# Attention values by DMA through DRAM and a mask in place of TensorE transposes

## What was changed

v is projected with tokens on partitions (the operands of the third matmul are exchanged). ScalarE copies k and v with two instructions. SyncE stores v (64 KB) to an internal DRAM tensor, waits for it, and reads it back with eight DMAs, one for each head pair, so that partition 16e+t holds batch t and heads e and 8+e. GpSimd multiplies that by a 0/1 mask into `vbd`; this takes the place of `vtb`, the transposes and VectorE's copies. In GpSimd's order the v blocks of chunk c come ahead of the k blocks of chunk c+1. Because SyncE's queue now serves attention, 9 of the initial loads move to ScalarE's queue behind its first exp, and another 18 behind its first softmax exp.

```diff
+        v_dram = [nc.dram_tensor("v_dram" + str(i), (128, 128), F32, kind="Internal").ap() for i in range(2)]
...
# SyncE
-            sp.dma_start(w_ff[:, :, :], d["w_ff"]).then_inc(ld_w, 16)
-            load_x(3)
-            load_x(4)
...
+            for c in range(NCH):
+                par = c % 2
+                sp.wait_ge(s_v, c + 1)
+                if c >= 2:
+                    sp.wait_ge(s_vc, 128 * (c - 1))
+                sp.dma_start(v_dram[par], kv[:, par, 1, :]).then_inc(s_vd, 16)
+                sp.wait_ge(s_vd, 16 * (c + 1))
+                if c >= 2:
+                    sp.wait_ge(s_vbd, c - 1)
+                for e in range(8):
+                    sp.dma_start(v_c[16 * e:16 * e + 16, par, :, :],
+                                 v_dram[par][:, 16 * e:16 * e + 16].rearrange("(o k) x -> k o x", o=CT)).then_inc(s_vc, 16)
# GpSimd
-                if not (isinstance(c, int) and c < 2):
-                    pool.wait_ge(s_vrep, 2 * c - 2)
-                pool.tensor_tensor(vtb[:, par, :, :, :],
-                                   bc(kv[:, par, 1, :].rearrange("p (o s) -> p o s", o=CT), 2, 8),
-                                   bc(bc(kmask[:, :], 1, CT), 3, 16), ALU.mult).then_inc(s_vtb, 1)
+            def v_heads(c, par):
+
+                pool.wait_ge(s_vc, 128 * (c + 1))
+                if c >= 2:
+                    pool.wait_ge(s_pv, c - 1)
+                pool.tensor_tensor(vbd[:, par, :, :, :], bc(v_c[:, par, :, :].rearrange("p o (h e) -> p (o h) e", h=2), 2, 8),
+                                   bc(bc(vmask[:, :], 1, 2 * CT), 3, 8), ALU.mult).then_inc(s_vbd, 1)
+                pool.wait_ge(s_vbd, c + 1)
             def attention(c, par, front, back, ahead, ahead2):
+                if front:
+                    v_heads(c, par)
                 if ahead:
-                    pool.wait_ge(s_vtb, c + 1)
                     k_heads(c + 1, 1 - par)
...
# TensorE
-                for i in range(3):
-                    mm = pe.matmul(bank[4][:, 128 * i:128 * i + 128], w_qkv[:, i, :], qin[:, par, :],
-                                   start=True, stop=True)
-                mm.then_inc(s_qkv, 1)
+                for i in range(2):
+                    pe.matmul(bank[4][:, 128 * i:128 * i + 128], w_qkv[:, i, :], qin[:, par, :], start=True, stop=True)
+                pe.matmul(bank[4][:, 256:384], qin[:, par, :], w_qkv[:, 2, :], start=True, stop=True).then_inc(s_qkv, 1)
...
-                    pe.wait_ge(s_vtb, c + 1)
-                    for pos in range(CT):
-                        mm = pe.transpose(bank[pos // 4][:, 128 * (pos % 4):128 * (pos % 4) + 128],
-                                          vtb[:, par, pos, :, :], ident[:, :])
-                        if pos % 4 == 3:
-                            mm.then_inc(s_vrep, 1)
-                        if pos == 3:
-                            newton_t(n)
+                    newton_t(n)
+                    newton_x(n)
                 if back:
                     pe.wait_ge(s_ptb, 2 * c)
-                    pe.wait_ge(s_vbd, 2 * c)
-                if front:
-                    newton_x(n)
+                    pe.wait_ge(s_vbd, c)
# ScalarE: 9 loads after exp_warm (w_ff, x groups 3 and 4, c2_w, c2_b, a_ff, b_ff, bias_ff, w_rec);
# late_loads(), 18 loads, after cond_exp(0) and ahead of kv_parts(0, 0)
+            act.dma_start(w_ff[:, :, :], d["w_ff"]).then_inc(ld_w, 16)
...
             cond_exp(0)
+            late_loads()
             act.wait_ge(zeros_set, ZEROS)
             kv_parts(0, 0)
...
-                act.activation(kv[:, par, :, :], bank[4][:, 128:384], ACT.Copy).then_inc(s_kv, 1)
+                act.activation(kv[:, par, 0, :], bank[4][:, 128:256], ACT.Copy).then_inc(s_kv, 1)
+                act.activation(kv[:, par, 1, :].rearrange("p (n h e) -> p h n e", n=8, h=2),
+                               bank[4][:, 256:384].rearrange("p (h n e) -> p h n e", h=2, n=8), ACT.Copy).then_inc(s_v, 1)
# VectorE
-            def v_heads(c, par, k):
-
-                dve.wait_ge(s_vrep, 2 * c + k + 1)
-                dve.tensor_copy(vbd[:, par, 8 * k:8 * k + 8, :, :],
-                                bank[k][:, :].rearrange("p (o h e) -> p o h e", o=8, h=8)).then_inc(s_vbd, 1)
```

More of the change, by code:

```diff
@@ L68, in build @@
         kmask = sb("kmask", [128, 8])
+        vmask = sb("vmask", [128, 8])
         c2_w = sb("c2_w", [128, 3, 128])
@@ L106, in build @@
         kv = sb("kv", [128, 2, 2, CH])
-        vtb = sb("vtb", [128, 2, CT, 8, 16])
+        v_c = sb("v_c", [128, 2, CT, 16])
         vbd = sb("vbd", [128, 2, CT * 2, 8, 8])
@@ L196, in build @@
             "u_1", "u_g", "u_2", "u_w", "n_sq", "n_fro", "n_neg", "n_sum", "n_rec", "n_x0"))
-        (s_qin, s_qkv, s_kv, s_qpar, s_kbd, s_vtb, s_vrep, s_vbd, s_sc, s_pmax, s_psub, s_exp, s_psum, s_prec,
+        (s_qin, s_qkv, s_kv, s_qpar, s_kbd, s_v, s_vd, s_vc, s_vbd, s_sc, s_pmax, s_psub, s_exp, s_psum, s_prec,
          s_pt, s_ptb, s_pv, s_att, s_attt, s_attc, s_o, s_res) = (sem(n) for n in (
-             "s_qin", "s_qkv", "s_kv", "s_qpar", "s_kbd", "s_vtb", "s_vrep", "s_vbd", "s_sc", "s_pmax",
+             "s_qin", "s_qkv", "s_kv", "s_qpar", "s_kbd", "s_v", "s_vd", "s_vc", "s_vbd", "s_sc", "s_pmax",
              "s_psub", "s_exp", "s_psum", "s_prec", "s_pt", "s_ptb", "s_pv", "s_att", "s_attt", "s_attc", "s_o",
@@ L226, in _ @@
             load_x(0)
-            for dst, src in ((w_qkv[:, :, :], "w_qkv"), (kmask[:, :], "kmask"), (w_o[:, :], "w_o")):
+            for dst, src in ((w_qkv[:, :, :], "w_qkv"), (kmask[:, :], "kmask"), (w_o[:, :], "w_o"),
+                             (vmask[:, :], "vmask")):
                 sp.dma_start(dst, d[src]).then_inc(ld_att, 16)
@@ L251, in _ @@
             sp.wait_ge(stored, 16 * (NCH // 2))
-        W_LOADS, U_LOADS, ATT_LOADS, FF_LOADS, V_LOADS, L1_LOADS = 16 * 1, 16 * 2, 16 * 4, 16 * 3, 16 * 2, 16 * 18
+        W_LOADS, U_LOADS, ATT_LOADS, FF_LOADS, V_LOADS, L1_LOADS = 16 * 1, 16 * 2, 16 * 5, 16 * 3, 16 * 2, 16 * 18
         @block.gpsimd
@@ L302, in k_heads @@
                 pool.wait_ge(s_kbd, c + 1)
-                if not (isinstance(c, int) and c < 2):
-                    pool.wait_ge(s_vrep, 2 * c - 2)
-                pool.tensor_tensor(vtb[:, par, :, :, :],
-                                   bc(kv[:, par, 1, :].rearrange("p (o s) -> p o s", o=CT), 2, 8),
-                                   bc(bc(kmask[:, :], 1, CT), 3, 16), ALU.mult).then_inc(s_vtb, 1)
+            def v_heads(c, par):
[5 more added lines that the diff above has]
+                pool.wait_ge(s_vbd, c + 1)
             def attention(c, par, front, back, ahead, ahead2):
+                if front:
+                    v_heads(c, par)
                 if ahead:
-                    pool.wait_ge(s_vtb, c + 1)
                     k_heads(c + 1, 1 - par)
[L313 to L320, removed]
+                if c == 9:
+                    split_recurrent()
+                if c == 10:
+                    inner_weights()
+                if c == 11:
+                    split_biases()
             pool.wait_ge(ld_att, ATT_LOADS)
@@ L409, in qkv @@
                     pe.wait_ge(s_qpar, 2 * c)
-                for i in range(3):
-                    mm = pe.matmul(bank[4][:, 128 * i:128 * i + 128], w_qkv[:, i, :], qin[:, par, :],
-                                   start=True, stop=True)
-                mm.then_inc(s_qkv, 1)
+                for i in range(2):
+                    pe.matmul(bank[4][:, 128 * i:128 * i + 128], w_qkv[:, i, :], qin[:, par, :], start=True, stop=True)
+                pe.matmul(bank[4][:, 256:384], qin[:, par, :], w_qkv[:, 2, :], start=True, stop=True).then_inc(s_qkv, 1)
             def ff_logits(t):
                 pe.wait_ge(s_res, NCH // NT * (t + 1))
-                if t == 0:
-                    pe.wait_ge(s_vbd, 2 * NCH)
                 if t >= 1:
@@ L465, in attention @@
                 if front:
-                    if back:
-                        pe.wait_ge(s_vbd, 2 * c)
-                    pe.wait_ge(s_vtb, c + 1)
-                    for pos in range(CT):
-                        mm = pe.transpose(bank[pos // 4][:, 128 * (pos % 4):128 * (pos % 4) + 128],
-                                          vtb[:, par, pos, :, :], ident[:, :])
-                        if pos % 4 == 3:
-                            mm.then_inc(s_vrep, 1)
-                        if pos == 3:
-                            newton_t(n)
+                    newton_t(n)
+                    newton_x(n)
                 if back:
                     pe.wait_ge(s_ptb, 2 * c)
-                    pe.wait_ge(s_vbd, 2 * c)
-                if front:
-                    newton_x(n)
+                    pe.wait_ge(s_vbd, c)
                 if c >= 2:
@@ L731, in _, with late_loads @@
             act.activation(exp_warm[:, :], ones[:, 0:1], ACT.Exp)
+            act.dma_start(w_ff[:, :, :], d["w_ff"]).then_inc(ld_w, 16)
+            for g in (3, 4):
```

(25 more changed lines are left out.)

## The program it belongs to

```python
qkv = einsum('sbe,fe->sbf', query, in_proj_weight).reshape(seq_len, bsz, H, 3, head_dim)
q, k, v = qkv[..., 0, :], qkv[..., 1, :], qkv[..., 2, :]
scores = einsum('sbhd,tbhd->bhst', q, k) * scaling     # s, t: the 16 batches; b: the position
probs  = softmax(scores, axis=-1)
attn   = einsum('bhst,tbhd->sbhd', probs, v).reshape(seq_len, bsz, embed_dim)
x = x + einsum('sbe,fe->sbf', attn, out_weight)
# then: a quantized feed-forward layer, an RNN, a complex scan with the inverse of V, a GRU, a small feed-forward layer
```

## Baseline

| | |
|---|---|
| median of 3 runs | 501.78 us (500.64 to 502.36) |
| profiled execution | 501.09 us, span 499.3 us |
| mean granted TensorE clock over the span | 0.673 of full |
| PE busy | 431.8 us (86%) |
| DVE busy | 348.4 us (70%) |
| ACT busy | 248.7 us (50%) |
| POOL (GpSimd) busy | 70.9 us (14%), of which kbd 30.8 and vtb 31.2 |
| first and last score matmul (L449) start | 12.4 us, 121.1 us |
| first k/v copy on ACT (L763) starts | 8.72 us |
| PE busy, 60 to 90 us | 27.54 of 30 us, granted clock 1.00 |

### Its profile

How to read it: one execution, slowest core, us unless ns; L and a number is a source line. 1 busy time by engine, 2 the same in 40 slices (tenths; PEclk the granted TensorE clock), 3 DMA queues, 4 the chain that set the end, 5 groups by cost and what they waited for, 6 DMA issues and landing times.

```text
span 499.3 us, 13266 instructions
## 1 busy us (share of the span) xinstructions
PE 431.8 (86%) x4530; PEld 317.1 (64%) x4530; DVE 348.4 (70%) x1883; ACT 248.7 (50%) x1207; POOL 70.9 (14%) x53
## 2 busy tenths in 40 slices
PE   5798989996989985888997998998998998997765
PEld 3586778884634454776676676676676776665432
DVE  4667657569422677888788788788788788788441
ACT  2323333331234655556656756755755756643534
POOL 4345655985000000000000000000000000000000
PEclk9989999999599996555555555555555555555556
DMA  8100000000000000000000000000000000000000
GB/s 232 36 2 1 3 1 1 4 1 1 2 0 1 1 1 2 2 2 2 2 1 13 1 1 12 0 0 11 0 0 11 0 0 12 1 2 13 1 0 21
DMA packets 6098, 4.98 MB, mean 10 GB/s; under 512 B 2370, under 2 KB 5380, under 8 KB 6052
## 3 DMA queue, kind: packets, MB, share of 16 engines
q1 hardware_dynamic: 5476, 4.17, 3.0%
q10 hardware_dynamic: 576, 0.21, 0.2%
HBM read 3.33 MB, written 1.05 MB: 9 GB/s over the span
## 4 chain that ended last, share of the span: by engine, by line
PE 57%; DVE 31%; ACT 6%; issue 4%; DMA 0%; DVEq 0%; ACTq 0%
PE psum L624 7%; PE psum L586 5%; PE psum L595 5%; PE psum L493 5%; PE psum L613 4%; PE psum L535 3%; PE psum L526 2%; DVE rh_hi L1266 2%; ACT g_r L834 2%; DVE rh_lo L1279 2%; DVE s_all L1255 2%; PE psum L403 2%; PE psum L711 2%; DVE hg_lo L1330 2%; DVE hg_hi L1326 2%
## 5 line engine op out<-in xcount | busy, mean ns | idle before, releaser
L592 PEld LDWEIGHTS psum<-hg_hi,w_lo 128*128 128x128 f16 x254 | 27.5, 108 | 52.7 <-DVE hg_hi L1326 47.0
L834 ACT ACTIVATE g_r<-psum 128x16 f32<-128x16 f32 x128 | 23.5, 184 | 74.1 <-PE psum L596 73.1
L592 PE MATMUL psum<-hg_hi,w_lo 128*128 128x16 f16 x254 | 43.4, 189 | 17.8 <-DVE hg_hi L1326 17.6
L1266 DVE TENSOR_TENSOR rh_hi<-g_r,hg 128x16 f16<-128x16 f32 x127 | 22.2, 175 | 31.8 <-ACT g_r L834 30.1
L624 PE MATMUL psum<-relu,w_d 128*64 128x256 f32 x128 | 43.3, 651 | 1.2 <-ACT relu L895 1.2
L854 ACT ACTIVATE add<-psum 128x16 f32<-128x16 f32 x128 | 23.9, 187 | 40.1 <-PE psum L596 37.8
L843 ACT ACTIVATE h_rnn<-psum,b_rnn 128x16 f32<-128x16 f32 x128 | 35.6, 278 | 14.8 <-PE psum L596 14.4
L595 PE MATMUL psum<-hg_lo,w_lo 128*128 128x16 f16 x254 | 36.9, 179 | 4.4
L1287 DVE TENSOR_TENSOR r_lo<-h_rnn,r_hi 128x16 f16<-128x16 f32 x128 | 22.4, 175 | 25.9 <-ACT r_hi L844 16.0
L593 PE MATMUL psum<-hg_hi,w_hi 128*128 128x16 f16 x254 | 39.6, 174 | 0.0
L299 POOL TENSOR_TENSOR kbd<-kv,kmask 128x1024 f32<-128x1024 f32 x16 | 30.8, 1927 | 49.4 <-PE psum L471 35.1
(11 more groups left out here) (213 smaller groups left out, 1350.3 us busy)
## 6 DMA issues: line engine op xcount, KB each, us to landing
out_t<-x_all SPq DMA_DIRECT2D x8, 128.0 KB, 1.9
x_all<-in_x SPq DMA_DIRECT2D x3, 256.0 KB, 5.9
w_ff<-in_w_ff SPq DMA_DIRECT2D x1, 512.0 KB, 5.6
w_rec<-in_w_rec SPq DMA_DIRECT2D x1, 256.0 KB, 4.8
w_qkv<-in_w_qkv SPq DMA_DIRECT2D x1, 192.0 KB, 2.5
x_all<-in_x SPq DMA_DIRECT2D x1, 192.0 KB, 4.0
c_w<-in_c_w SPq DMA_DIRECT2D x1, 192.0 KB, 5.5
w_gx<-in_w_gx SPq DMA_DIRECT2D x1, 192.0 KB
```

Of the source, the lines that this page charges most:

```text
L592: pe.matmul(ps, w_lo[:, w, :], hi, start=False, stop=False, skip_group_check=True)
L834: act.activation(g_r[:, :], gate(0, odd)[:, cols], ACT.Sigmoid).then_inc(g_rs, 1)
```

## On the chip

The edit cost 3.5% of the run time.

| | before | after |
|---|---|---|
| median | 501.33 us (500.64 to 502.36, 4 runs) | 519.86 us (514.89 to 521.11, 4 runs) |
| ratio, 95% interval | | 1.0349 [1.0278, 1.0421] |
| span of the profiled execution | 499.3 us | 517.3 us |
| scores of chunk 0 start | 12.4 us | 19.5 us |
| scores of chunk 15 start | 120.7 us | 140.6 us |

The kernel is 18.5 us slower. The feed-forward layer starts 18.3 us later and the span is 18.0 us longer: everything behind attention takes the time that it took, and the loss lies between 0 and 158 us. 7.1 us of it are there when the first scores start; the 15 steps from chunk 0 to chunk 15 take 121.1 us in place of 108.4, which is 12.7 more; the end of the stage gives 1.6 back.

What follows compares the result with a forecast made beforehand. The prediction took the DMA round trip ahead of GpSimd's k blocks to bound attention: 12 us over 15 steps, plus 6 to 8 us at the start and 1 to 2 us at the end, about +21 us; forecast 523 us, range 506 to 545.

Steps and rivals of the forecast that it cites:

- the start: Before chunk 0: 27 loads move to ScalarE's queue, 18 ahead of the first k/v copy; first chunk 6 to 8 us later.
- a loop over two chunks: Attention stage: scores wait for the DMA round trip through GpSimd's order; two chunks need about 16 us, 12 us more over 15 steps.
- the 8 us of a steady chunk: Attention loop: two chunks in about 16 us, 8 each, set against an average of about 7.2 before.
- the low clock: In the new gaps of the attention stage: a lower granted clock would add to the +21 us; no size given.
- the queue of load issues: ScalarE's queue before chunk 0: loads at 0.47 us each start the first chunk 6 to 8 us later, never won back.
- the last v blocks, the tail term: End of the attention stage: the last v blocks add 1 to 2 us.
- removing the transposes: Attention chunks: without transposes and VectorE's copies, about 0.9 us a chunk back, some 14 us over 16, if nothing else bounds.
- the rival time of 488 us: Attention stage: loads hide behind the rest of a chunk, 0.9 us a chunk kept whole, about 488 us; faster 0.08.
- The sum of +21 us: Whole kernel: loop 12 us, start 6 to 8 us and last v blocks 1 to 2 us, together about +21 us.
- the loop: Attention chunks: 8 us each where the average was about 7.2, 12 us more over 15 steps.

## Review

### Why the prediction was right, and where its terms were off

The forecast was 523 us, the time is 519.9. The main cause of the slowdown is the order of GpSimd's work: the v blocks of chunk c, which wait for a DMA round trip (store, eight loads, landing), stand ahead of the k blocks of chunk c+1, for which the scores wait. With that order exchanged and nothing else, the loss fell from 3.5% (3.9% in a second series) to 1.4%. The rest is the start: the same loads moved to ScalarE's queue in the kernel before, and nothing else, cost 7.1 us (506.1 for 499.0). With both undone and v still going through DRAM, the kernel took 498.8 us beside 500.0, ratio 0.996 [0.993, 0.999].

- The prediction said that a loop over two chunks comes to bound the stage: the scores of one chunk, its copy of the next k and v, the round trip, two GpSimd operations, the scores two chunks on. The mechanism is right; the chain of waits runs through exactly these. Its size, 16 us for two chunks or 12 us over the stage, came out near the measured 12.7 us partly by luck. Three terms were too large: the copy was put 3.5 us behind the scores, as it came in about half of the chunks before the change, and came after 2.4 in the chunk read afterwards, where VectorE had begun its side work while the scores waited; the store landed in 1.55 us, not 2.0; the last load in 1.8, not 2.0. So two steady chunks, 8 to 10, took 14.3 us. And the 8 us of a steady chunk were set against 7.2 us, the average before the change, which holds the heavier chunks, where a steady one took 6.3. The same working with 14.3 us would have given 15 x 7.15 = 107 us for 108.4, no loss at all.
- What made up the 12.7 us: steady chunks went from 6.3 to about 7.1 us, heavier chunks stayed long, and the three steps from chunk 11 to chunk 14 took 25.6 us for 18.3; in them TensorE ran partly at the lower of its two clock levels (1.2 for 2.4 GHz), with a burst of scores at 1.15 us for 0.71. The forecast named the low clock only as something that might be added. It is not the main cost: in a second execution of the same kernel the six steps from chunk 6 to chunk 12 ran at the full clock and took 43.9 us for 40.9, and its 15 steps took 118.1 us, 9.7 more than before. How the remaining 3.0 us, and what is left outside those six steps, divide between clock and waits was not isolated.
- The prediction said that the queue of load issues delays the start by 6 to 8 us: right, the first copy started 8.2 us later and the scores of chunk 0 7.1 us later. One issue takes about 0.45 us on ScalarE, as it did on SyncE, and 18 of them stood ahead of the first k/v copy, 9 more ahead of the first softmax exp. The Trainium skill, DMA: Bandwidth & Descriptors, section "Issuing engines are not separate DMA queues", says that these queues feed the same DMA engines; its rules for kernel authors add that spreading saves only the sequencer's issue time. Here that saving was worth nothing to v: the first store of v left at 17.40 us with the 27 loads on ScalarE, where they held back the copy that makes v, and at 17.44 us with them on SyncE, where they held back the store itself. On ScalarE they held back k and the first scores too.
- The prediction said that the last v blocks add 1 to 2 us: wrong in sign. From the scores of chunk 15 to the feed-forward layer it took 17.2 us for 18.8 before. The last v blocks were ready at 146.4 us, 6 us before their matmuls at 152.5, so they held nothing up. Where the 1.6 us come from is open. VectorE's copies are not it: with the order exchanged and these copies gone as well, the same stretch took 18.8 us.
- The prediction said that removing the transposes would give 0.9 us a chunk if nothing else bound the stage: mis-sized. With the order exchanged, where a steady chunk waited for no DMA, it went from 6.32 to 5.90 us, 0.42 us. Four of the eight transposes had filled TensorE while VectorE made the Newton step between two matmuls; without them TensorE waits for it. So the rival time of 488 us, with these 0.9 us a chunk kept whole, was not reached even with both costs removed: that kernel took 498.8.
- The sum of +21 us for +18.5 is too high by the tail term (expected +1.5, was -1.6); the start was near (7 for 7.1) by its own working, the loop (12 for 12.7) by errors that cancelled. With v stored twice, one after the other, the kernel took 534.6 us, 14 to 17 more by the ratios, where half a store for each of 15 steps gives about 11. So a longer round trip is paid in full; why it cost more than its own length was not isolated.

### What to carry to other kernels

When a DMA round trip takes the place of work on an engine, look at what stands behind its consumer in that engine's order: an in-order engine that waits for slow data holds back the urgent work behind it, and exchanging two lines can hide nearly the whole trip. Count load issues on the engine that has to issue them: clearing one queue helps only if the engine that takes them over has nothing urgent behind them. The worth of removed matmuls is not their duration but what the next one waits for once they are gone. And when a new loop length is set against an old one, take both from the same kind of chunk; one steady chunk against an average over all of them is no comparison.

### What the runs showed of the hardware

- The round trip of 64 KB through DRAM took about 7 us: 1.55 us for the store, 3.6 us for eight issues at about 0.47 us each, 1.77 us for the last landing. The Trainium skill, DMA: Bandwidth & Descriptors, section "Anatomy of one DMA", puts a fixed cost of about 2.0 us on a DMA of GpSimd's path, most of it the write receipt; on SyncE's queue the two medians here were 1.5 and 1.7 us.
- TensorE's granted clock differed between two executions of one kernel with the same waits in it. The changed kernel had 0.89 from 30 to 60 us and 0.94 from 60 to 90 us in one, 0.94 and 1.00 in the other, with a busy share of TensorE of 79% and 76% in the second stretch. With a second store in the round trip it was 0.83 from 60 to 90 us; with GpSimd's order exchanged 0.89 from 30 to 60 us and 1.00 from 60 to 120; before the change 1.00 throughout 30 to 120 us. The Trainium skill, TensorE: Matmul & The Clock Gate, section "What's actually happening", says that the clock follows how busy TensorE has been. The kernels with more waiting do tend to the lower values, but the two executions of one kernel show that the same waits do not always lower it.
- The DMA of v, with 1024 pieces of 64 bytes a chunk to load, and what else moved beside it took 14% of the DMA engines' time in the kernel with the order exchanged (60 to 120 us). The chunks beside it ran at 5.90 us, TensorE's listed waits from 84 to 104 us being the one of 0.4 us a chunk for VectorE. Where GpSimd had side work the round trip showed again, with one wait of 1.07 us.
